# Order and banks in a feed-forward stage, and ScalarE's order in an attention stage, of a four-part kernel

**Profiler page.** The page is one execution under the profiler, slowest core; times in us unless marked ns, Lnnn a source line. Parts: engine busy times, 40 slices in busy tenths (PEclk is TensorE's granted clock), DMA queues, the critical chain, the costliest instruction groups (busy, mean ns, idle before and its releaser), DMA issues. The chain is left out here.

```text
span 1637.6 us, 35511 instructions
## 1 busy us (share of the span) xinstructions
PE 1223.1 (75%) x11434; PEld 878.0 (54%) x11434; DVE 1146.8 (70%) x2848; ACT 958.8 (59%) x2343; POOL 856.2 (52%) x886
## 2 busy tenths in 40 slices
PE   5888884899999878799999987852213577788890
PEld 3666662566666645466666664531011466677880
DVE  3676763899999856489999986647777775683043
ACT  3666663788888733478888863334444556654340
POOL 4676766777776622377776762232113214541655
PEclk9898986999999989999999999976555788879995
DMA  2000002000000001000000000020030324325651
GB/s 62 2 2 2 2 2 64 2 5 5 5 2 2 2 13 33 15 2 5 6 4 2 2 1 14 4 66 12 26 104 18 110 76 135 117 84 182 212 167 51
DMA packets 67082, 66.39 MB, mean 41 GB/s; under 512 B 18157, under 2 KB 46935, under 8 KB 66903
## 3 DMA queue, kind: packets, MB, share of 16 engines
q1 hardware_dynamic: 62807, 55.73, 11.0%
q0 software_dynamic: 4096, 8.40, 1.6%
HBM read 46.10 MB, written 15.93 MB: 38 GB/s over the span
## 5 line engine op out<-in xcount | busy, mean ns | idle before, releaser
L632 POOL TENSOR_TENSOR lt_t_sin<-lt_raw,lt_rot 128x512 f32<-128x512 f32 x128 | 161.9, 1285 | 168.6 <-ACT lt_raw L834 157.1
L1744 ACT ACTIVATE re_add<-re_link 128x8 f32<-128x8 f32 x512 | 111.2, 217 | 164.5 <-DVE re_link L1938 159.2
L1938 DVE TENSOR_TENSOR_SCAN re_link<-re_mul,re_add 128x24 f32<-128x24 f32 x512 | 107.2, 209 | 74.7 <-ACT re_add L1744 42.2
L641 POOL TENSOR_TENSOR lt_t_cos<-lt_t_cos,lt_t_sin 128x1024 f32<-128x1024 f32 x64 | 151.2, 2363 | 0.6
L1542 PE MATMUL ps<-re_xgT,re_ring 128*128 128x128 f32 x736 | 115.7, 308 | 37.2 <-ACT re_xgT L1725 22.6
L647 POOL TENSOR_TENSOR lt_prob<-lt_prob,lt_rden 128x512 f32<-128x512 f32 x128 | 133.2, 1042 | 19.3 <-DVE lt_rden L1028 19.3
L862 ACT ACTIVATE lt_prob<-lt_prob 128x512 f32<-128x512 f32 x128 | 80.7, 631 | 88.3 <-DVE lt_prob L1012 88.3
L698 PE MATMUL ps<-lt_wqkv,lt_hT 128*128 128x512 f32 x256 | 123.9, 607 | 9.4 <-ACT lt_hT L827 5.9
L1542 PEld LDWEIGHTS ps<-re_xgT,re_ring 128*128 128x128 f32 x736 | 103.3, 217 | 48.3 <-issue 47.9
L1447 POOL DMA_INDIRECT re_xg_hbm<-re_tok,re_slots x64 | 64.4, 1006 | 95.0 <-DVE re_slots L2129 77.4
L801 PE MATMUL ps<-lt_raw,lt_w 128*128 128x512 f32 (+1 forms) x192 | 92.7, 634 | 25.6 <-DVE lt_hid L1075 11.6
(11 more groups left out here) (277 smaller groups left out, 3480.2 us busy)
## 6 DMA issues: line engine op xcount, KB each, us to landing
re_ring<-re_pack_hbm SPq DMA_DIRECT2D x92, 256.0 KB, 2.7
re_res_hbm<-re_res SPq DMA_DIRECT2D x20, 256.0 KB, 3.3
lt_older<-A SPq DMA_DIRECT2D x16, 127.0 KB
re_pack_hbm<-re_late SPq DMA_DIRECT2D x1, 2032.0 KB
X<-L_attn_x_dram SPq DMA_DIRECT2D x3, 512.0 KB
lt_wqkv<-L_ffn_wqkv_dram SPq DMA_DIRECT2D x2, 768.0 KB, 7.7
out_dram<-X SPq DMA_DIRECT2D x3, 512.0 KB, 3.5
re_xg_hbm<-re_xg SPq DMA_DIRECT2D x1, 1472.0 KB, 13.1
```

The source lines that it names most:

```text
L632: pool.tensor_tensor(t[:, :, :, to], u[:, :, :, frm], r[:, :, to].unsqueeze(2).to_broadcast([P, 2, LH, half]), ALU.mult)\
L641: pool.tensor_tensor(t, t, t_sin[:, :], ALU.add).then_inc(roped, 1)
L1744: act.activation(add[:, i % 2, t + 1, :, H_], link[:, i % 2, t, :, A_], ACT.Tanh).then_inc(h_sb, 1)
L1938: dve.tensor_tensor_scan(row[0], row[1], row[2], 0.0, ALU.mult, ALU.add).then_inc(linked, 1)
```

**Timings so far.**

- time, median of 3 runs: 1635.03 us (1631.65 to 1635.84)
- the profiled execution's own time: 1639.57 us
- its span in the profile: 1637.6 us
- TensorE (PE) busy: 1223.1 us, 75%
- VectorE (DVE) busy: 1146.8 us, 70%
- ScalarE (ACT) busy: 958.8 us, 59%
- GpSimd (POOL) busy: 856.2 us, 52%
- granted TensorE clock, mean of the span: 0.879

**Task.**

```python
def _layer(x, wqkv, qs, ksc, wo, lg, lb, w1, b1, w2, b2):
    h = shift_token(x)
    q, k, v = jnp.split(h @ wqkv, 3, axis=-1)          # 8 heads of 64 each
    q = l2norm(q) * qs
    k = l2norm(k) * ksc
    q, k = rotary_xpos(q, k)
    o = local_attention(q, k, v)                       # windows of 64, own and previous one
    x = x + o @ wo
    h = shift_token(x)
    h = (h - h.mean(-1)) / sqrt(var + 1e-05) * lg + lb
    a, g = jnp.split(h @ w1 + b1, 2, axis=-1)          # 341 wide each
    h = a * jax.nn.gelu(g, approximate=False)
    x = x + h @ w2 + b2
    return x
for l in range(2):
    x = _layer(x, wqkv[l], ...)
```

**Change tried.** In the feed-forward stage the bank of a chunk alternates with the group as well: chunk c of group m uses bank (m + c) % 2, where it was c % 2. The first up product of a group waits for the second gate of the group before, where it waited for the third; and VectorE makes the third gate, and scales the next group's input, before it adds up the older group. In attention, ScalarE copies raw k and the two halves of turned probabilities before it takes the second exponential, where it took that exponential right behind the copy of raw q.

```diff
@@ -796,9 +796,9 @@
                     m = l * NG + g
                     pe.wait_ge(fT_sb, m + 1)
                     for c, (at, size) in enumerate(HC):
-                        pe.wait_ge(hid_sb, 3 * m + (c - 1 if c else 0))
+                        pe.wait_ge(hid_sb, max(0, 3 * m + c - 1))
                         for bank, col in ((F_A, at), (F_G, HID + at)):
-                            mm = pe.matmul(ps[0:size, bank + c % 2, :], w1[:, col:col + size], fT,
+                            mm = pe.matmul(ps[0:size, bank + (m + c) % 2, :], w1[:, col:col + size], fT,
                                            start=True, stop=True)
                         mm.then_inc(fa_ps, 1)
 
@@ -909,7 +909,7 @@
                     act.wait_ge(wo_ps, m)
                     act.copy(oT[:, :], ps[:, T_O, :]).then_inc(oT_sb, 1)
 
-                pipeline(NT, [(copy_raw_q, 1), (exps_1, 3), (copy_raw_k, 1), (copy_pT_0, 4), (copy_pT_1, 4), (copy_v, 1),
+                pipeline(NT, [(copy_raw_q, 1), (copy_raw_k, 1), (copy_pT_0, 4), (copy_pT_1, 4), (exps_1, 3), (copy_v, 1),
                               (pair_v, 1), (square, 1), (copy_q, 2), (copy_hT, 0), (copy_oT, 4), (rnorms, 1),
                               (exps_0, 2)])
 
@@ -932,8 +932,8 @@
                     m = l * NG + g
                     for at, size in HC[c:c + 1]:
                         act.wait_ge(fa_ps, 3 * m + c + 1)
-                        act.wait_ge(hid_sb, 3 * m + (c - 1 if c else 0))
-                        act.activation(gate[0:size, c % 2, :], ps[0:size, F_G + c % 2, :], ACT.Gelu,
+                        act.wait_ge(hid_sb, max(0, 3 * m + c - 1))
+                        act.activation(gate[0:size, (m + c) % 2, :], ps[0:size, F_G + (m + c) % 2, :], ACT.Gelu,
                                        bias=b1g[0:size, c:c + 1]).then_inc(gelu_sb, 1)
 
                 def f_gelu_0(g):
@@ -1072,8 +1072,8 @@
                     for at, size in HC[c:c + 1]:
                         dve.wait_ge(gelu_sb, 3 * m + c + 1)
                         dve.wait_ge(fy_ps, max(0, m - 1))
-                        dve.scalar_tensor_tensor(out=hidden(m, c)[0:size, :], in0=ps[0:size, F_A + c % 2, :],
-                                                 scalar=b1a[0:size, c:c + 1], in1=gate[0:size, c % 2, :],
+                        dve.scalar_tensor_tensor(out=hidden(m, c)[0:size, :], in0=ps[0:size, F_A + (m + c) % 2, :],
+                                                 scalar=b1a[0:size, c:c + 1], in1=gate[0:size, (m + c) % 2, :],
                                                  op0=ALU.add, op1=ALU.mult).then_inc(hid_sb, 1)
 
                 def f_gate_0(g):
@@ -1114,8 +1114,8 @@
                               (norm_squares, 1), (softmax_shift_0, 2), (softmax_shift_1, 2)])
 
                 dve.wait_ge(ffn_w, 16 * N_FFN_W * (l + 1))
-                pipeline(NG, [(f_gate_0, 2), (f_centre_next, 0), (f_gate_1, 2), (f_variance_next, 0), (f_result, 3),
-                              (f_gate_2, 2), (f_scale_next, 0)])
+                pipeline(NG, [(f_gate_0, 2), (f_centre_next, 0), (f_gate_1, 2), (f_variance_next, 0),
+                              (f_gate_2, 2), (f_scale_next, 0), (f_result, 3)])
             dve.wait_ge(y_sb, LAYERS * NG)
```

**Effect.** Run time went down by 1.1%.

| | before | after |
|---|---|---|
| time, median of 4 runs each | 1634.82 us (1631.65 to 1635.84) | 1616.73 us (1610.75 to 1621.18) |
| ratio, with its 95% interval | | 0.9893 (0.9862 to 0.9924) |
| the profiled execution | 1639.57 us, span 1637.6 | 1613.35 us, span 1610.5 |
| PE, DVE, ACT, POOL busy, us | 1223.1, 1146.8, 958.8, 856.2 | 1202.6, 1137.4, 958.6, 877.9 |

The change takes 18.1 us off the median. The two profiled executions differ by more, 27.1 us of span, so the span has to be cut into stages before anything is read from it. The cuts are the starts of rows: the first turned input of a layer, its first up product, and the last sum.

The account below looks back on a forecast made before the run. It took TensorE's wait for VectorE's third gate to bound feed-forward groups, and a three-engine loop without slack to bound attention tiles. 1635 - 21 (feed-forward) - 2 (attention) = 1612 us, between 1604 and 1624.

Parts of the forecast that it names:

- 21 us less from the feed-forward stage: Feed-forward, both layers: all 14 waits of TensorE behind the down products vanish, 14 x 1.5 = 21 us.
- 2 us less from attention: Attention, 64 tiles: ScalarE's row stays as long within 0.05 us; 2 us are taken off in all.
- 1.5 us for each of 14 waits: Feed-forward, 7 waits a layer: TensorE's 1.53 us idle behind the down products was to vanish each time.
- 8.6 us for a group: Feed-forward: a group was to take about 8.6 us instead of 10.11, up products following down products at once.
- the alternating banks: Feed-forward: the first up product uses the second chunk's bank, read much earlier, so it can follow the down products at once.
- lose one wait: Attention: VectorE loses one wait and gets it back before the next maximum, leaving ScalarE's row within 0.05 us.
- The slower course: Attention: copies of turned tiles hold ScalarE up about 0.5 us a tile, 32 us, ending at 1646 us; chance 0.03 slower.
- within 0.05 us: Attention: ScalarE's row as long as before; raw k's copy waits for its product ending 417.83, replacing the exponential's 0.19 us wait.

**Why the prediction was right, and which of its terms were not.**

It said 1612 us within 1604 to 1624: 21 us less from the feed-forward stage, 2 us less from attention. The median was 1616.73 us against 1634.82. Nearly all of the cause was seen; one small term had the wrong sign. The two misses, 2 us too little from the feed-forward stage and about 5 us too much from attention, partly cancel, so the total owes a little to luck.

**The main cause: the up products of a feed-forward group no longer wait until VectorE has added up the group before the last.** The prediction held that TensorE stood idle behind the down products because VectorE had to add up the older group, which needs those very down products, before it made the third gate that the next up product asked for. That is shown. With only VectorE's order changed (gate and scaling first, sum last) the kernel took 1610.39 us against 1631.90, and a group 8.35 us instead of 10.11. With ScalarE's attention order put back and the rest of the change kept it took 1607.66 us. With only the attention order changed it took 1635.52 us. The moved step also makes VectorE's scaling shorter (1.71 to 0.69 us), but that isn't the cause: the scaling stood behind the third gate, and VectorE then waited 1.23 us for the gelu before its next gate.

**Its size: 23 us, not 21.** The prediction took 1.5 us for each of 14 waits, the idle time in the row, and 8.6 us for a group. Twelve of the waits went without anything in their place, two became waits of 1.00 us for the group's input, and a group became 1.76 us shorter, 8.35 us. The idle time is counted from the modelled end of the down products (2.84 us after their start); without a wait, the up products start 2.68 us after it, so 0.16 us of overlap come back along with the wait, and 0.08 us within the up products (5.47 to 5.39). The two stages lost 12.0 and 11.2 us; what the groups in the middle don't account for lies in the first and last groups.

**The banks were half of the reasoning and almost none of the effect.** The prediction named the alternating banks beside the new order. Each of the two is a way round the same wait. The order alone gives the full 8.35 us a group, since the third gate then ends 1.23 us before the up products start; TensorE is busy for all of the 8.35 us in that trace. The banks alone give 8.80 us, since VectorE's sequence of sum, third gate and scaling then makes the next first gate late. Both together gain nothing over the order in the traces: the two feed-forward stages take 72.2 and 71.4 us with both, 72.2 and 71.5 with the order alone.

**Attention: foretold as 2 us less, found as about 3 us more in the steady tiles.** The prediction saw rightly that the tile is a loop through TensorE, VectorE and ScalarE without slack, that the second exponential's wait would be replaced by a wait of the copy of raw k, and that VectorE would lose one wait (0.31 us before its copy of the turned keys) and get it back: 0.20 us now stand before its sum of squares, and the wait before the next maximum grew from 0.39 to 0.58 us. The slower course that it named, the copies of turned tiles holding ScalarE up by 0.5 us, did not come: those copies start without a wait. The prediction failed in taking the new wait to be the old one "within 0.05 us". The exponential used to start at 417.87, 0.04 us after the end of VectorE's shift (417.14 + 0.69); the copy of raw k starts at 402.79, 0.12 us after the modelled end of its product (400.79 + 1.88). That is 0.08 us, as much as the whole difference of a tile, 9.40 against 9.32 us, and over 20 steady tiles of a layer it is 188.0 against 186.4 us, the same within 0.1 us in three traces with the new order and in four with the old. With TensorE's output projection moved behind the next tile's q and k products, so that the copy of raw k no longer waits, a tile took 9.28 us: the wait lies in the loop. In the time of whole runs an effect of this size isn't resolved, because the first eight tiles of one and the same layer vary by up to 2.5 us between executions.

**What stays open.** The whole change was measured twice, 18.1 us and 24.2 us below the kernel before (ratios 0.9893 and 0.9852). In the first set the four runs fall apart, 1610.75 and 1613.35 us at a mean granted clock of 0.878 and 0.883, 1620.12 and 1621.18 at 0.872; only one of the four has a trace, so where those 8 us lie isn't shown. Two other traces, both with ScalarE's old attention order and with the new feed-forward order, suggest a place: an execution of 1618.82 us at 0.874 lies 3.0, 3.6 and 2.7 us above one of 1607.77 us at 0.882 in window attention and in the two attention stages, and 0.7 and 0.8 us in the two feed-forward stages. The terms as measured, 23 us off and about 3 on, would put the change at about 1615 us, between the two sets.

**What to carry to other kernels.**

Where an engine works through a fixed list, look for a step that waits for a late result and stands ahead of one that somebody else is waiting for: moving the late step to the end of the round gave 1.76 us a group here, with no other buffer. Before double buffering is added for such a wait, ask when the value would be there if the order alone were right. In a loop without slack, swapping one wait for another of equal forecast length is no gain, and terms of a few hundredths of a microsecond a tile need the hand-over between the engines in question, read from a row of that very pair.

**What the runs showed of the hardware that was not expected.**

VectorE's scaling of 128x512 f32 with both inputs in SBUF took 1.71 us in the kernel before, where it ran beside GpSimd's addition of 128x512 (1.65 us). With the sum moved back the two no longer overlap, and they took 0.69 and 1.26 us. The Trainium skill's page "GPSIMD Engine Reference" (8. Key points) says that GpSimd shares its SBUF interfaces with VectorE and names VectorE's instructions with two SBUF inputs as a case of contention; this trace agrees, and puts a price on it: 1.02 us for VectorE and 0.39 us for GpSimd on this pair. In the kernel before this cost little, as the first gate was not yet due; with the banks alone the 1.71 us stand, by the trace, ahead of the first gate that the third chunk waits for, in the group of 8.80 us.

In attention the same two engines meet, and there GpSimd alone pays. Its pair of rotation products starts while VectorE's unit-length scaling (128x1024 f32, both inputs in SBUF) still runs. They overlap for 0.12 us in the kernel before, 0.56 in the kernel after and 1.07 with the projection moved, and the pair takes 2.51, 2.94 and 3.45 us: each time it grows by as much as the overlap does, within 0.01 us, while VectorE's scaling stays at 1.21 to 1.22 us. With the whole change GpSimd's busy time rises by 21.7 us, and these products alone rise by 25.3 (161.9 to 187.2). No cost of it shows in the tiles: the one with the longest rotation is the shortest of the three (9.28 us).

The hand-over from TensorE to ScalarE (0.12 us from the modelled end of a 128x512 product to the start of its copy) was longer than that from VectorE to ScalarE (0.04 us): 402.67 to 402.79 in the trace after, 417.83 to 417.87 in the trace before. TensorE's ends are modelled, so part of the difference may lie in the model.
